# Expert-weight loads issued by ScalarE, residual stores issued by SyncE, and other PSUM banks and slots for the routing fills

**Profiler page.** The page is one execution under the profiler, slowest core; times in us unless marked ns, Lnnn a source line. Parts: engine busy times, 40 slices in busy tenths (PEclk is TensorE's granted clock), DMA queues, the critical chain, the costliest instruction groups (busy, mean ns, idle before and its releaser), DMA issues.

```text
span 954.2 us, 15585 instructions
## 1 busy us (share of the span) xinstructions
PE 860.6 (90%) x5165; PEld 740.8 (78%) x5166; DVE 547.2 (57%) x1579; ACT 446.2 (47%) x1130; POOL 266.0 (28%) x392
## 2 busy tenths in 40 slices
PE   5999999999999999998888979879763999999995
PEld 4788889988899889997676858758662777888884
DVE  5777666666666666664766757848567622232321
ACT  3666656656656656664524433343333622323221
POOL 1233222332233222332020210602452322322222
PEclk9999999999999999999998999989785999999998
DMA  8001998000000000000392444616994232333332
GB/s 307 2 1 31 289 295 212 1 1 2 1 1 1 23 1 1 1 2 1 111 173 39 76 90 89 146 31 171 253 309 152 34 50 46 54 48 52 50 50 29
DMA packets 64450, 76.90 MB, mean 81 GB/s; under 512 B 3328, under 2 KB 56704, under 8 KB 64256
## 3 DMA queue, kind: packets, MB, share of 16 engines
q1 hardware_dynamic: 55104, 64.61, 26.6%
q0 software_dynamic: 7152, 9.34, 6.2%
q10 hardware_dynamic: 2128, 2.10, 0.7%
HBM read 30.65 MB, written 28.61 MB: 62 GB/s over the span
## 4 chain that ended last, share of the span: by engine, by line
PE 34%; DMA 7%; DVE 5%; SPq 2%; ACT 1%; issue 1%; POOL 0%; POOLq 0%; DVEq 0%; ACTq 0%
PE bank_y L1688 7%; DMA b_VW_lo<-b_VWs_lo 4%; PE bank_s L40 2%; PE bank_s L42 2%; PE bank_s L41 2%; SPq L903 2%; PE bank_o L1679 2%; PE bank_s L1538 1%; DMA out_dram<-b_y,b_rows 1%; PE bank_y L40 1%; PE bank_q L40 1%; PE bank_t L40 1%; PE bank_y L42 1%; PE bank_y L41 1%; PE bank_q L42 1%
## 5 line engine op out<-in xcount | busy, mean ns | idle before, releaser
L271 POOL TENSOR_TENSOR a_prob<-a_prob,a_rinv 128x128 f32<-128x128 f32 (+1 forms) x256 | 124.2, 506 | 307.8 <-DVE a_rinv L363 305.6
L334 DVE TENSOR_TENSOR a_pT_lo<-bank_t,a_pT_hi 128x384 fp32r<-128x384 f32 x128 | 70.5, 551 | 99.2 <-ACT a_pT_hi L286 99.2
L286 ACT ACTIVATE a_pT_hi<-bank_t 128x384 fp32r<-128x384 f32 x128 | 62.8, 491 | 115.6 <-PE bank_t L476 115.6
L297 ACT ACTIVATE a_prob<-a_masked,a_negmax 128x128 f32<-128x128 f32 (+1 forms) x256 | 113.9, 453 | 0.0
L1064 POOL DMA_INDIRECT out_dram<-b_y,b_rows x39 | 62.8, 1609 | 160.3 <-DVE b_y L1470 157.3
L396 DVE CUSTOM_DVE_ANT_0 a_masked<-bank_s,a_causal 128x128 f32<-128x128 f32 (+1 forms) x256 | 80.2, 351 | 9.2 <-PE bank_s L42 9.2
L1463 DVE TENSOR_TENSOR b_xT_lo<-bank_o,b_xT_hi 128x256 fp32r<-128x256 f32 x39 | 16.6, 424 | 118.8 <-ACT b_xT_hi L1180 118.8
L40 PE MATMUL bank_s<-a_kT_hi,a_qT_hi 128*128 128x128 f32 (+1 forms) x256 | 80.9, 316 | 0.0
L1688 PE MATMUL bank_y<-b_We,b_interT 128*128 x312 | 75.4, 385 | 2.2 <-issue 1.2
L40 PE MATMUL bank_y<-a_WprojT_hi,a_oT_hi 128*128 128x256 f32 x256 | 72.7, 284 | 3.2 <-DVE a_oT_lo L334 3.2
L1044 POOL TENSOR_TENSOR b_prob<-b_prob,b_rinv 128x1024 f32<-128x1024 f32 x16 | 30.5, 1904 | 151.7 <-DVE b_rinv L1254 151.7
(11 more groups left out here) (345 smaller groups left out, 2411.5 us busy)
## 6 DMA issues: line engine op xcount, KB each, us to landing
slots<-a_nobody SPq DMA_DIRECT2D x1, 16641.0 KB, 68.7
b_VW_hi<-b_VWs_hi SPq DMA_DIRECT2D x16, 512.0 KB, 7.1
b_VW_lo<-b_VWs_lo SPq DMA_DIRECT2D x16, 512.0 KB, 10.0
b_W<-in_L_ffn_w_kernel_dram SPq DMA_DIRECT2D x16, 512.0 KB, 8.2
b_rows<-slots SPq DMA_DIRECT2D x39, 129.0 KB, 2.1
b_We<-in_L_ffn_wo_kernel_dram SPq DMA_DIRECT2D x8, 512.0 KB, 12.4
a_stage<-n_L_attn_weight_qkv_dram SPq DMA_DIRECT2D x5, 512.0 KB, 8.8
x_WqT<-in_L_xattn_Wq_dram SPq DMA_DIRECT2D x1, 2048.0 KB, 8.4
```

What stands on the lines that cost most here:

```text
L271: pool.tensor_tensor(prob[:, u % 3, a:b], prob[:, u % 3, a:b], rinv[:, u % 4, i:i + 1].to_broadcast([P, b - a]), ALU.mult)\
L286: act.activation(dst.hi, src, ACT.Copy).then_inc(half[n], 1)
L297: act.activation(prob[:, u % 3, a:b], masked[:, u % 2, a:b], ACT.Exp, scale=-1.0, bias=negmax[:, u % 4, i:i + 1], accum_out=rowsum[:, u % ...
L334: dve.tensor_tensor(dst.lo, src, dst.hi.bitcast(F32), ALU.subtract).then_inc(free[n], 1)
```

**Timings so far.**

| | before |
|---|---|
| time, median of 3 runs | 955.29 us (948.82 to 955.96) |
| the profiled execution's own time / its span | 955.96 us / 954.2 us |
| TensorE busy | 860.6 us (90%) |
| VectorE busy | 547.2 us (57%) |
| ScalarE busy | 446.2 us (47%) |
| GpSimd busy | 266.0 us (28%) |
| mean granted TensorE clock | 0.966 |

**Computes.**

```python
x = x + attn(layernorm(x), weight_qkv, weight_proj)        # causal, 16 heads of 128, 4 KV heads
x = x + xattn(layernorm(x), ctx, mask, Wq, Wk, Wv, Wo)     # 64 context tokens, 16 heads, 8 KV heads
# then, with x normalized again as n:
gate_logits = n @ gate_kernel                              # 8 experts
weights, indices = top_k(gate_logits, 2); weights = softmax(weights)
h = silu(n @ w0[e]) * (n @ w1[e])                          # 256 -> 512, for the two chosen experts
x = x + sum(weights * (h @ wo[e]))
```

**Patch.** Five edits go together. (1) The loads of `W` and `We` are issued by ScalarE within slots (3,0), (3,2), (3,3) and (4,1), not by SyncE. (2) The stores of finished rows are issued by SyncE, behind the `VW` moves of the same pair, not by ScalarE in `pack`. (3) The `rt` fills are placed ahead of the `vw` fills of slot (p,2), and `gate` behind them. (4) `gate` and `rank` take banks in rotation, not always `y1`. (5) The high parts of the first four weight pieces are made earlier.

```diff
-        if 1 <= p < PAIRS - 1 and (t, part) == (2, 1):
-            fills = [("rt", p - 1, c) for c in range(HC)] + fills
-        if 1 <= p < PAIRS - 1 and (t, part) == (3, 0):
-            fills = [("gate", p - 1, 0)] + fills
-        if (p, t) == (PAIRS - 1, 2):
-            fills = [("rt", p - 1, c) for c in range(HC)] if part == 0 else [("gate", p - 1, 0)]
+        if 1 <= p < PAIRS and t == 2:
+            fills = [("rt", p - 1, c) for c in range(HC)] + fills if part == 0 else fills + [("gate", p - 1, 0)]
...
     def use_fill(name, banks, i):
-        n = "y1" if name[0] in ("gate", "rank") else banks[i % len(banks)]
-        order.use(n, name, READER.get(name[0], "both"))
+        order.use(banks[i % len(banks)], name, READER.get(name[0], "both"))
...
         def _(sp):
...
+            def store_x(g):
+                first, n = GROUPS[g]
+                sp.wait_ge(y_added, first + n)
+                if g > 0:
+                    sp.wait_ge(x_stored, 16 * g)
+                sp.dma_start(out[first * P:(first + n) * P, :].rearrange("(t p) k -> p t k", p=P),
+                             x_all[:, first:first + n, :]).then_inc(x_stored, 16)
...
                     move(p, b)
-                    if (p, b) == (PAIRS - 1, 0):
-                        for i in range(NM):
-                            at = ("m", p, i)
-                            sp.wait_ge(free[order.bank(at)], order.free(at))
-                        for e in (0, 1):
-                            load_w(e)
-            for e in range(4):
-                load_we(e)
-            for moved in VW_moved:
-                sp.wait_ge(moved, 64 * PAIRS)
-            for e in (2, 3):
-                load_w(e)
-            sp.wait_ge(shifted, 2 * NT)
-            for e in (4, 5):
-                load_w(e)
-                load_we(e)
-            sp.wait_ge(y_done, NT)
-            for e in (6, 7):
-                load_w(e)
-                load_we(e)
+                if p > 0:
+                    store_x(p - 1)
+            for g in (GL - 1, GL):
+                store_x(g)
...
         def _(act):
...
             def pack(g):
 
                 first, n = GROUPS[g]
-                store_x(g)
...
                 if places_at(p, t) is not None:
                     exp_gap(places_at(p, t))
+                if (p, t) == (PAIRS - 1, 0):
+                    for e in (0, 1):
+                        load_w(e)
+                    for e in range(4):
+                        load_we(e)
+                if (p, t) == (PAIRS - 1, 3):
+                    for e in (4, 5):
+                        load_w(e)
+                        load_we(e)
                 if (p, t) == (PAIRS, 1):
                     exp_gap(GL - 1)
-                    store_x(GL)
+                    act.wait_ge(y_done, NT)
+                    for e in (6, 7):
+                        load_w(e)
+                        load_we(e)
                     pack_again(GL)
...
                     pack(packs_at(p, t))
+                if (p, t) == (PAIRS - 1, 2):
+                    for moved in VW_moved:
+                        act.wait_ge(moved, 64 * PAIRS)
+                    for e in (2, 3):
+                        load_w(e)
+                    split_hi(0, 1)
                 if (p, t) == (PAIRS, 0):
-                    split_hi(0, 1)
+                    split_hi(2, 3)
             exp_gap(GL)
-            split_hi(2, 3, 4, 5)
+            split_hi(4, 5)
```

More of the change, by code:

```diff
@@ L1120, in exp_gap, with load_w, load_we @@
                 act.activation(gap[:, 0:n], gap[:, 0:n], ACT.Exp).then_inc(gap_exp, 1)
+            def load_w(e):
+                for half_of, w in enumerate((w0, w1)):
+                    act.dma_start(W.lo[:, 2 * e + half_of, :].bitcast(F32).rearrange("p (c n) -> p c n", c=HC),
+                                  w[e].rearrange("(c p) n -> p c n", p=P)).then_inc(w_loaded[e], 16)
+            def load_we(e):
+                act.dma_start(We[:, e, :, :], we[e].rearrange("(c p) n -> p c n", p=P)).then_inc(we_loaded, 16)
             def split_hi(*of):
```

**Forecast.** Bound in the last pair by a chain from ScalarE's high parts to VectorE's low parts, routing and scatter, TensorE waiting; 6 + 4 + 1.5 + 2, less about 1, gave 12.5 us more: 968 us, range 957 to 982 us.

**After the run.** The kernel now needs 0.55% more time.

| | before | after |
|---|---|---|
| time, median of 13 runs each | 953.96 us (948.82 to 956.44) | 957.96 us (956.45 to 961.37) |
| ratio to before, 95% interval | | 1.0055 [1.0036, 1.0075] |
| the profiled execution's own time / its span | 955.96 / 954.2 us | 958.15 / 956.4 us |
| TensorE, VectorE, ScalarE busy | 860.6, 547.2, 446.2 us | 857.5, 547.3, 446.9 us |
| mean granted TensorE clock | 0.966 | 0.965 |

The kernel became slower by 0.55%, which is 5.2 us of 953.96 (3.4 to 7.2 us by the interval). The ratio is taken over all runs and is not the quotient of the medians, which are 4.0 us apart; 5.2 us is used from here on. The direction was forecast; the size, 12.5 us, was not. The profiled execution of before was itself 2.0 us slower than the median of its kernel, that of after only 0.2 us: the spans of the two traces differ by 2.2 us only.

What follows compares the result with a forecast made beforehand.

Steps and rivals of the forecast that it cites:

- Eight issues hold ScalarE for 4.4 to about 10 us in slot (3,0), which costs 6 us: Slot (3,0): eight transfers issued ahead of ScalarE's high parts, with 0.6 us to spare, cost 4 to 9 us, say 6.
- The loads beside it lengthen the scatter by 2 us: Last pair: the scatter shares the DMA engines with 4 MB of loads beside the moves, estimated at 2 us more.
- Six issues in slot (3,3) cost 4 us: Slot (3,3): six transfers ahead of ScalarE's high parts cost 3.3 to 11.5 us, less 1.1 us to spare, say 4.
- Six issues in slot (4,1) cost 1.5 us: Slot (4,1): six transfers issued near the end of the routing chain, put at 1.5 us more.
- The bank that rank holds hides behind the same delay: Slot (3,1): scores need rank's bank until VectorE has read it; mostly hidden behind the same delay, no size given.
- The earlier high parts bring nothing: First weight pieces: making high parts earlier gains nothing, as VectorE makes the low ones only after the tile table.
- The other side, VW moves that land 2 to 3 us earlier: Pairs 1 and 2: moves land 2 to 3 us earlier, ScalarE's issues stay cheap; about 951 us (within 1%: chance 0.3).

**Why the direction was right and the size wrong.**

The main cause of the slowdown is that ScalarE is held while it issues the expert weights' transfers, ahead of the high parts that VectorE and TensorE wait for. With the loads of slots (3,0) and (3,3) put behind those high parts, on the same queue and with all other edits kept, the kernel took 951.56 us, ratio to before 1.0005 [0.9985, 1.0024], for 1.0055 [1.0036, 1.0075] of the change. With all loads given back to SyncE and the other edits kept it took 951.93 us, 1.0014 [0.9994, 1.0034]. The loads moved to ScalarE with the earlier high parts, and all other edits left out, gave the whole loss (957.20 us, 1.0065 [1.0041, 1.0089]).

Point by point, the forecast being 12.5 us more and the measured difference 5.2 us. Places are given by the start of ScalarE's exponential in each slot, counted from that of slot (3,0); the rows are one execution of each kernel.

- *Eight issues hold ScalarE for 4.4 to about 10 us in slot (3,0), which costs 6 us.* The hold was right: 6.5 us (656.06 to 662.57), after which VectorE stood idle 4.56 us for the high parts. This is the first step that failed: I took the delay to pass whole down the chain, with the 8.82 us of waiting for the scatter behind it in series. But 5.42 us of them were idle time of VectorE at a wait for a landing (676.99), and after the change that engine came to this wait at 677.66 and found nothing left of it. The delay was 8.3 us at the exponential of slot (3,1) and 4.2 us at that of (3,2). The 8.3 us are not the hold alone: with rank on its old bank they were 4.5 us, and 1.1 us at (3,2); with the loads alone moved they were 4.9 and 1.7 us.
- *The loads beside it lengthen the scatter by 2 us.* They did not: the last of its four transfers landed 8.8 us after its issue before, and 4.0 us after the change. Before, SyncE issued the first `VW` moves at 665.95, among these transfers; after, TensorE's delay held them back to 673.61. That loads beside it can lengthen it is true all the same: it took 6.2 us with both sets of issues behind the high parts, the loads then still moving, and 3.3 us with the loads on SyncE and none moving; but in neither kernel did VectorE wait for it. The Trainium skill says in "DMA: Bandwidth & Descriptors", under "Issuing engines are not separate DMA queues", that issuing on several engines saves only the time in which a sequencer starts the transfers, usually small beside the transfer itself. The runs agree in that the queue alone changed no time (951.56 us with the loads on ScalarE's queue behind the high parts, 951.93 us on SyncE's); but the issuing time was what counted here, 6.5 us of an engine that others waited for.
- *Slot (3,2) has no term in the sum.* The change also puts there, ahead of the exponential of slot (3,3), a wait for the landing of the `VW` moves, four issues of 3.84 us in all (687.93 to 691.77) and two high parts of W. VectorE was ready for that exponential at 690.95 and it began at 693.73, 2.8 us late. With the loads on SyncE it began 0.04 us behind that point, with the loads alone moved 4.35 us. The profile's chain of the kernel after goes through this wait and these issues. No run moved them by themselves.
- *Six issues in slot (3,3) cost 4 us.* From the exponential of (3,3) to the last `rt` copy the way grew from 20.0 to 22.1 us, 2.1 us; but that exponential was itself late, and from the point at which VectorE was ready for it the way grew from 20.0 to 24.9 us, 4.8 us for slots (3,2) and (3,3) together. The six issues ended at 698.08, and VectorE stood idle 2.44 us for the high parts behind them. Moved behind alone, they changed the time by less than can be told (956.08 us, 1.0052 [1.0033, 1.0070]); moving only the eight of slot (3,0) gave 954.41 us, 1.0030 [1.0015, 1.0044]. The second half of the loss goes only when both are moved; why the two do not add up is not shown.
- *Six issues in slot (4,1) cost 1.5 us.* From the `rt` copy of slot (4,0) to that of (4,1) it took 9.98 us before (703.35 to 713.33) and 10.16 after (705.64 to 715.80): 0.2 us. ScalarE had waited there for VectorE in any case.
- *The bank that rank holds hides behind the same delay.* By the times largely so: with rank on its old bank the kernel took 954.73 us, 1.0050 [1.0032, 1.0069], for 1.0055. But TensorE waited 7.42 us for the bank, and without that the trace was 3.1 us ahead at slot (3,2); a cost of up to 3 us is not excluded.
- *Left out of the sum: two gains.* `gate` no longer stands in slots (1,3) and (2,3), ahead of the work for the next pair. From the exponential of (2,3) to that of (3,0) it took 17.86 us for 19.59, 1.73 us less, in every kernel that has this edit; in pair 2 this was free, as the 16 matmuls fell where TensorE had waited. In pair 1 the way from (1,2) to (1,3) grew from 20.63 to 22.33 us, but the kernel with the loads alone moved, which is the same as before up to there, took 21.74, so how much of the gain was paid back is not known. The second gain is the clock. From the exponential of (3,2) to the point at which VectorE was ready for (3,3) it took 13.71 us before and 9.56 after, 4.15 us less. The `gate` matmuls began 2.2 us behind that exponential in both kernels, but took 1.92 us for 3.56 and the 14 score matmuls behind them about 0.23 us each for 0.43. TensorE was granted a mean of 0.80 of full speed from 668 to 694 us before and 0.96 after, with 0.75 for 1.00 in the 16 us ahead of that.
- *The earlier high parts bring nothing.* Right: VectorE began the low parts of W right behind the tile table, at 727.56 us, later than before (725.10). They were not free either: 2.0 of the 2.8 us in slot (3,2) are the two of them.
- *The other side, VW moves that land 2 to 3 us earlier:* ScalarE waited 5.16 us for the store behind the moves in slot (2,2), for 5.11 us at the moves before. Nothing was gained.

Summed over the traces: -1.7 up to slot (3,0), +4.2 by slot (3,2), -4.15 from there until VectorE was ready for (3,3), +4.8 from that point to the last `rt` copy, which gives 3.1 us by the first silu (99.72 for 96.61 us from slot (2,3)). The remaining 2 us to the timed 5.2 are not explained: the ruler leaves out what lies ahead of slot (2,3), where executions of the same code differ by more than that (14.15 and 18.77 us for one slot).

**What to carry to other kernels.**

A transfer's issue is work of the engine that issues it. Before it is moved to an engine that computes, look for the instruction behind it and for how long its result has been waited for: with eight and six issues in front of the high parts the kernel was 5.2 us slower, and with the same issues behind them no loss could be measured (951.56 us, 1.0005 [0.9985, 1.0024]), though the eight still held the engine for 5.9 us. A half-idle engine (47% here) can have 1 us to spare in one place and 9 us in the next. The waits that guard a transfer move with it: here the wait for the `VW` moves went from SyncE, which had nothing else to do, to ScalarE.

When a delay is added to a chain, look along it for waits whose end doesn't depend on the delay, such as a transfer under way. They take part of it up (5.42 us of waiting here), and a sum of all delays then says too much. And compare kernels from marks that the change cannot have moved: the exponential of slot (3,3), itself 2.8 us late, hid more than half of what was lost around it.

**What the runs showed of the hardware.**

The price of one issue is not a constant. On ScalarE's queue, empty at the start, the four W loads took 0.5 us each, and the four We loads behind them 0.66, 0.58, 1.18 and 1.98 us in turn, as this part of the kernel after's chain shows; the engine was held longer as more got under way:

```profile
658.08 0.66 ACTq L1098
658.77 0.58 ACTq L1098
659.38 1.18 ACTq L1098
```

That is not the whole of it: the four W loads of slot (3,2) held ScalarE 0.37, 1.49, 1.39 and 0.49 us in turn. What sets the price of one issue is not shown.

A scatter's landing depended on what was already moving when it was issued. The last of its four transfers took 8.8 us in the kernel before, where `VW` moves had been issued 2.2 us ahead of it; 6.2 us with both sets of issues behind the high parts, where expert loads were still moving; and 3.3 us with the loads on SyncE, where nothing else moved and the `VW` moves followed 3.0 us behind it.

TensorE's half clock moved with its wait rather than adding to it. Before, it waited 5.03 us and the next 16 matmuls took 3.56 us, the scores behind them 0.43 us each. After, the wait was 7.42 us one slot earlier, with 0.43 us scores behind it and 1.92 us for those 16 matmuls, which now came after 0.72 us of waiting. The granted clock was 0.50 from 682 to 690 us before and from 660 to 668 us after. Of the clock's two levels of 1.2 and 2.4 GHz, that is the lower, and of the scores of slots (3,1) to (3,3) either kernel ran one set wholly or mostly at it.
